# Graph layer on one Trainium2 core: the queue engine's row-by-row fetch of each middle round's last tile is kept in every second round, and GpSimd gathers that tile in the others

### Which function is being tuned?

```python
h = relu(layernorm(x))
# _L0_gnn_ref(h, edge_attr_64, src, dst, ...)
sender_features = nodes[senders]                       # h[src]: one row of 256 for each edge
msg_in = concatenate([sender_features, edges], axis=-1)
messages = msg_in @ W_message
agg = segment_sum(messages, receivers)                 # by dst
h = _layer_norm(relu(agg) + nodes, ln_aggr_scale, ln_aggr_bias)
nodes_out = _relu_mlp_skip(h, [mlp_W0, mlp_W1, mlp_W2], [mlp_b0, mlp_b1, mlp_b2])
nodes_new = _layer_norm(nodes + nodes_out, ln_out_scale, ln_out_bias)
x = x + nodes_new
```

### What does the change do?

The 24 middle rounds are walked in 12 pairs (`TWICE`). In the first round of a pair SP fetches the 128 rows of slot 63 as before. In the second round GpSimd gathers them with one more indirect DMA. The loops of SP and of TensorE have two rounds in their body, and TensorE's wait counts for pairs, rows and edges are those of the new order. SP also reads only 12 rounds' row numbers from `src` ahead of the loop.

```diff
--- before.py
+++ after.py
@@ -41,6 +41,8 @@
     XB, real = XB
 
     ENDS = min(max(real - (NG - 1) * G, 1), G)
+
+    TWICE = (ROUNDS - 2) // 2
     NX = NB // XB
 
 
@@ -350,9 +352,9 @@
                 load_edges(k, 0, k + 1)
             for s in range(XS):
                 sp.wait_ge(h_stored[s], 16 * len(range(s, NX, XS)))
-            for i in range(1, ROUNDS - 1):
+            for i in range(1, ROUNDS - 1, 2):
                 sp.dma_start(row_src[:, i, :], src[0:1, :, i * RT + RT - 1], allow_slow_non_contiguous=True).then_inc(row_src_in, 16)
-            sp.wait_ge(row_src_in, 16 * (ROUNDS - 2))
+            sp.wait_ge(row_src_in, 16 * TWICE)
             row_regs = registers(nc.sync, BY_ROW)
 
             def load_rows(i):
@@ -364,10 +366,12 @@
                         sp.dma_start(ring[lane_at:lane_at + 1, RT - 1, 0:D], h_table[bass.ds(at[q], 1), :]
                                      ).then_inc(rows_in[c], 16)
 
-            with nc.Fori(1, ROUNDS - 1, engines=[mybir.EngineType.SP], hint_back_edge=True) as i:
+            with nc.Fori(0, TWICE, engines=[mybir.EngineType.SP], hint_back_edge=True) as h:
                 for k in range(RG):
-                    load_edges(k, i, i * RG + k + 1)
-                load_rows(i)
+                    load_edges(k, h * 2 + 1, (h * 2 + 1) * RG + k + 1)
+                load_rows(h * 2 + 1)
+                for k in range(RG):
+                    load_edges(k, h * 2 + 2, (h * 2 + 2) * RG + k + 1)
             for k in range(RG):
                 load_edges(k, ROUNDS - 1, (ROUNDS - 1) * RG + k + 1)
             sp.wait_ge(tables, 1)
@@ -411,7 +415,7 @@
                 pool.wait_ge(h_stored[s], 16 * len(range(s, NX, XS)))
             for g in range(RG, NG):
                 pool.wait_ge(group_free, g + 1)
-                gather(g, h_table, landed(g), ENDS if g == NG - 1 else G - 1 if g % RG == RG - 1 and g < NG - RG else G)
+                gather(g, h_table, landed(g), ENDS if g == NG - 1 else G - 1 if g % (2 * RG) == 2 * RG - 1 and g < NG - RG else G)
             pool.wait_ge(tables, 1)
             passes = numbers(nc.gpsimd, registers(nc.gpsimd, 1), whole, 0, NB)[0]
             with nc.gpsimd.If(passes > 1):
@@ -525,11 +529,15 @@
                 open_acc(a)
 
             def group(p, i, k, last_by, tiles=G):
-
-                g = i * RG + k
+                middle = last_by == "SP" or last_by == "GpSimd"
+
+                g = (i * 2 + (1 if last_by == "SP" else 2) if middle else i) * RG + k
                 steered = numbers(nc.tensor, regs, steer_flat, g * W, *[1] * G, G - 1, 1, T)
                 closes, visit = steered[CLOSES], floored(nc.tensor, visit_reg, regs[VISIT])
-                pe.wait_ge(edges_in[k], (p * ROUNDS + i + 1) * 16)
+                if middle:
+                    pe.wait_ge(edges_in[k], (i * 2 + (2 if last_by == "SP" else 3)) * 16)
+                else:
+                    pe.wait_ge(edges_in[k], (p * ROUNDS + i + 1) * 16)
                 pe.wait_ge(onehots, p * NG + g + 1)
                 if last_by == "raw":
                     pe.wait_ge(raw_ready, k + 1)
@@ -537,25 +545,30 @@
                 def rows_of(j):
 
                     rounds = p * ROUNDS + i
+                    h = i
                     slot = k * G + j
                     pair = slot // PT
                     if last_by == "raw":
                         return
                     if slot == RT - 1 and last_by == "SP":
                         for c in range(P // BY_ROW):
-                            pe.wait_ge(rows_in[c], rounds * (16 * BY_ROW))
+                            pe.wait_ge(rows_in[c], (h + 1) * (16 * BY_ROW))
                         return
                     if slot % PT:
                         return
-                    if last_by == "SP" and pair == RG * PAIRS - 1:
-                        pe.wait_ge(gathered[pair], rounds * (16 * (PT - 1)))
+                    if last_by == "SP" or last_by == "GpSimd":
+                        if pair == RG * PAIRS - 1:
+                            before = h * (16 * (2 * PT - 1))
+                            pe.wait_ge(gathered[pair], before + (16 * (PT - 1) if last_by == "SP" else 16 * (2 * PT - 1)))
+                        else:
+                            pe.wait_ge(gathered[pair], h * (2 * 16 * PT) + (16 * PT if last_by == "SP" else 2 * 16 * PT))
                         return
 
                     short = 0
-                    if k == RG - 1 and last_by != "SP":
+                    if k == RG - 1:
                         short = PT - min(max(ENDS - j, 0), PT)
                         if pair == RG * PAIRS - 1:
-                            short += ROUNDS - 2
+                            short += TWICE
                     pe.wait_ge(gathered[pair], rounds * (16 * PT) - short * 16)
 
                 def tile(j):
@@ -591,9 +604,11 @@
 
             for k in range(RG):
                 group(0, 0, k, "raw")
-            with nc.Fori(1, ROUNDS - 1, engines=[mybir.EngineType.PE], hint_back_edge=True) as i:
+            with nc.Fori(0, TWICE, engines=[mybir.EngineType.PE], hint_back_edge=True) as h:
                 for k in range(RG):
-                    group(0, i, k, "SP")
+                    group(0, h, k, "SP")
+                for k in range(RG):
+                    group(0, h, k, "GpSimd")
             for k in range(RG):
                 group(0, ROUNDS - 1, k, "last", ENDS if k == RG - 1 else G)
             with nc.tensor.If(passes < 2):
```

### Where does the old version spend its time?

How to read it: one execution, slowest core, us unless ns; L and a number is a source line. 1 busy time by engine, 2 the same in 40 slices (tenths; PEclk the granted TensorE clock), 3 DMA queues, 4 the chain that set the end, 5 groups by cost and what they waited for, 6 DMA issues and landing times.

```text
span 2146.2 us, 41742 instructions
## 1 busy us (share of the span) xinstructions
PE 1641.7 (76%) x6722; PEld 1116.6 (52%) x6723; DVE 959.4 (45%) x4118; ACT 401.0 (19%) x1191; POOL 1568.9 (73%) x1645
## 2 busy tenths in 40 slices
PE   0169769769767887788788887888888788888786
PEld 0047547547545655555455555555555455545454
DVE  7865445335334433344343444434343434434345
ACT  4851112112111111111111111111111111111112
POOL 7447777777777777777777777777777777777772
PEclk9979889889888989999998999989999999999999
DMA  8995646655664665566466466466466456556551
GB/s 332 345 213 166 165 133 178 170 152 155 165 167 132 174 167 157 143 171 175 126 174 168 133 167 172 136 163 173 131 171 166 140 159 172 155 143 170 146 156 56
DMA packets 369199, 356.14 MB, mean 166 GB/s; under 512 B 256288, under 2 KB 312672, under 8 KB 369152
## 3 DMA queue, kind: packets, MB, share of 16 engines
q0 software_dynamic: 78576, 214.67, 35.5%
q1 hardware_dynamic: 232672, 88.13, 16.8%
q10 hardware_dynamic: 57904, 52.85, 8.0%
HBM read 329.01 MB, written 26.48 MB: 166 GB/s over the span
## 4 chain that ended last, share of the span: by engine, by line
POOL 44%; issue 21%; SPq 20%; PE 7%; DMA 3%; ACT 3%; DVE 1%; DVEq 0%; ACTq 0%; POOLq 0%
POOL ring L396 44%; SPq L364 14%; SPq L302 3%; PE acc_banks L563 2%; SPq L317 1%; PE agg_bank L447 1%; DMA xs<-x 1%; ACT xs L695 1%; ACT ring L695 1%; SPq L303 1%; DMA ring<-h_table,src_all 1%; PE agg_bank L452 1%; PE y_bank L435 1%; PE z_bank L435 1%; PE acc_banks L571 1%
## 5 line engine op out<-in xcount | busy, mean ns | idle before, releaser
L396 POOL DMA_INDIRECT ring<-h_table,src_all x1573 | 1504.0, 956 | 519.9 <-issue 474.9
L563 PE MATMUL acc_banks<-ring,onehot 128*128 128x320 f32 x3322 | 1074.0, 471 | 376.1 <-DMA ring<-h_table,src_all 244.4
L563 PEld LDWEIGHTS acc_banks<-ring,onehot 128*128 128x128 f32 x3322 | 640.0, 203 | 766.3 <-issue 583.9
L1094 DVE TENSOR_SCALAR onehot<-iota,dst_rel 128x128 f32<-128x128 f32 x1664 | 350.8, 296 | 293.2 <-PE acc_banks L563 274.0
L752 DVE TENSOR_TENSOR visit_rows<-agg_bank,visit_rows 128x256 f32<-128x256 f32 x98 | 41.6, 424 | 805.8 <-PE agg_bank L452 793.3
L611 ACT ACTIVATE uT<-z_bank,fp 128x128 f32<-128x128 f32 x196 | 78.9, 453 | 1282.5 <-PE z_bank L441 1282.5
L447 PE MATMUL agg_bank<-wm,ST 128*128 128x256 f32 (+1 forms) x582 | 171.3, 417 | 0.0
L447 PEld LDWEIGHTS agg_bank<-wm,ST 128*128 128x128 f32 (+1 forms) x582 | 111.9, 205 | 60.6 <-issue 41.8
L617 ACT ACTIVATE r_bank<-y_bank,fp 128x128 f32<-128x128 f32 x196 | 58.6, 337 | 288.5 <-PE y_bank L435 285.6
L452 PE MATMUL agg_bank<-wl,u 128*128 128x256 f32 x392 | 110.7, 405 | 0.0
L435 PEld LDWEIGHTS y_bank<-u,wl 128*128 128x128 f32 x784 | 102.9, 192 | 5.1
(11 more groups left out here) (168 smaller groups left out, 1033.7 us busy)
## 6 DMA issues: line engine op xcount, KB each, us to landing
ring<-edges SPq DMA_DIRECT2D x208, 256.0 KB, 6.3
ring<-h_table SPq DMA_DIRECT2D x3072, 1.0 KB
ring<-h_table,src_all POOLq DMA_INDIRECT x1573, 2.8
xs<-x SPq DMA_DIRECT2D x14, 896.0 KB, 9.2
h_table<-xs SPq DMA_DIRECT2D x14, 896.0 KB, 5.6
h_in<-h_table ACTq DMA_DIRECT2D x98, 128.0 KB
visit_rows<-h_table ACTq DMA_DIRECT2D x98, 128.0 KB
visit_rows<-x ACTq DMA_DIRECT2D x98, 128.0 KB
```

Source lines behind the costliest of these rows:

```text
L396: nc.gpsimd.indirect_dma_start(out=ring[:, g % RG * G + j, 0:D], out_offset=None, in_=rows, in_offset=bass.IndirectOffsetOnAxis(ap=src_all ...
L563: return nc.tensor.matmul(acc_of(at), onehot[:, (k % OG) * G + j, :], ring[:, k * G + j, :], start=False, stop=True, skip_group_check=True)
L1094: op = nc.vector.tensor_scalar(onehot[:, ((k + AHEAD) % OG) * G + j, :], iota[:, :], dst_rel[:, bass.ds((g + AHEAD) * G + j, 1)], None, AL ...
```

### How fast was the old version?

| | before |
|---|---|
| median time of 3 runs | 2150.71 us (2147.26 to 2151.82) |
| time of the profiled execution | 2148.07 us |
| its span in the trace | 2146.2 us |
| mean granted TensorE clock | 0.916 |
| PE busy | 1641.7 us, 76% |
| GpSimd (POOL) busy | 1568.9 us, 73% |
| DVE busy | 959.4 us, 45% |
| ACT busy | 401.0 us, 19% |

### Faster or slower?

New time over old: 1.0049, so close to no change.

| | before | after |
|---|---|---|
| median, 10 runs each | 2148.35 us | 2158.62 us |
| range | 2143.03 to 2152.29 us | 2155.79 to 2163.05 us |
| time of the profiled execution | 2148.07 us | 2159.23 us |
| its span | 2146.2 us | 2157.4 us |
| mean granted TensorE clock | 0.916 | 0.943 |

The ratio is 1.0049, 95% interval 1.0037 to 1.0061: 10.3 us slower by the medians.

A forecast was written before the change was run, and what follows sets the result against it. The prediction took GpSimd, issuing gathers back to back, to bound the middle rounds: 2150.7 us + 15.0 for 12 more gathers - 2.0 for recovered waits and shorter gathers = 2163.7 us, range 2157 to 2169; slower 0.90.

The forecast's parts named there:

- the starting value: Time of the kernel before from which the forecast sum starts: 2150.7 us.
- the very term of the forecast: Middle rounds: 12 gathers added to GpSimd, which sets the pace, cost 12 x 1.254 us = 15.0 us, all on the path.
- SP's lateness does not reach GpSimd: Middle rounds: the ring gives GpSimd a round of lead, so SP's 128 single-row transfers a round do not visibly hold it back.
- The strongest way out that the forecast named: Contention with SP's transfers stretches gathers by 10 ns or more; halving them returns 15.7 us, time stays 2150 us; same 0.07.
- the 2 us taken off for recovered waits and shorter gathers: GpSimd: shorter waits for TensorE and slightly shorter gathers beside fewer SP transfers together give back 2 us.
- The waits of GpSimd for TensorE that the forecast summed to 4.0 us: First third: GpSimd's waits for TensorE except one of 13.8 us, single 0.3 us intervals; at most 17.8 - 13.8 = 4.0 us return.

### Why the prediction came out right, and where its sum was off

The forecast was slower, 2163.7 us or 13.0 us above the kernel before; measured were 10.3 us, at a ratio of 1.0049 (1.0037 to 1.0061), and 10.3 us again in a second set of runs (ratio 1.0047, 1.0033 to 1.006). The time, 2158.62 us, lies in the stated range of 2157 to 2169 us, near its lower end: 2.4 of the 5.1 us between forecast and result are the starting value, a median of 3 runs (2150.7 us) where 10 runs gave 2148.35 us.

The main cause. GpSimd sets the pace of the middle rounds, and the change gives it 12 more gathers. Two kernels that differ only in 24 gathers, without any rows from SP, took 2176.28 and 2146.21 us: 30.1 us, or 1.253 us for each gather, all of it on the time. Twelve cost 15.0 us by that, the very term of the forecast (12 x 1.254 us, read from 319 gathers in 400 us). The last digit of that agreement is luck, since the 30.1 us are known to some 4 us only (an estimate from the intervals of the two ratios). The changed kernel with its 12 gathers left out and nobody fetching those tiles lay 5.4 us below the kernel before, where the changed kernel lay 10.3 us above: 15.7 us for the 12. In traces of both kernels from one chip, GpSimd's gathers and the gaps before them grew by 11.2 + 3.8 = 15.0 us.

SP's relief is worth little if anything. The forecast said that SP's lateness does not reach GpSimd, since a ring of 8 groups lies between them. It held: SP's waits for free groups rose from 90.1 to 956.0 us, TensorE did 748 matmuls instead of 672 between 200 and 400 us, and GpSimd 160 gathers instead of 159. TensorE's waits for SP's rows shrank from 117.2 to 15.7 us, and its waits for gathered tiles grew by 89.5 us. With SP's rows half dropped and wholly dropped, and nobody gathering them, the kernel took 2146.18 and 2146.21 us: the last 1536 single-row transfers cost 0.0 us. The strongest way out that the forecast named, that contention with these transfers stretches each gather by 10 ns, is refuted: among kernels with paired loops on one chip, the mean gather is 958 ns without any of the transfers and 959 ns with all 3072, which is 1508.8 - 1506.5 = 2.3 us over all 1573 gathers. The forecast also priced that way out too high. If all 3072 transfers stretched a gather by 10 ns, halving them would be worth about half of its 15.7 us; to return 15.7 us the stretch would have to be some 20 ns.

The step that was mis-sized is the 2 us taken off for recovered waits and shorter gathers; 15.0 - 10.3 = 4.7 us were missing. The waits of GpSimd for TensorE that the forecast summed to 4.0 us were no waits to recover: each is 0.3 us long, like the gap before every other gather, and that gap was 0.305 us on average before (494.1 us in 1621) and after (499.4 us in 1639). The largest piece that did come back stood in no term of the sum. From VectorE's last operation to the end it took 5.3 us before and 2.8 us after, and 5.1 and 2.6 us in a second pair: 2.5 us each time. It does not come from the share of the work. With the loops alone rewritten in pairs, and SP and GpSimd doing all that they did before, this end took 2.6 us, and the kernel ran 2.8 us faster than before (ratio 0.9985, 0.9976 to 0.9994). All five kernels with paired loops have 2.6 to 3.1 us there. The kernel before loads more program code after VectorE's last operation than the changed kernel (3 packets against 1 in the instruction queue), two of them when the data of the last store have stopped moving. Of the other kernels with paired loops, those with 1 packet there have 2.6 us to the end, and the two in which SP fetches no rows have 2 packets and 2.9 and 3.1 us. That these loads are what holds up the end is inferred from this order and their place in the traces.

Open is the rest, 2.2 us of the 4.7, and it is not clear of noise. The intervals of the two ratios leave 8.0 to 13.1 us and 7.1 to 12.9 us for the change, and 15.0 - 2.5 = 12.5 us lies in both. Two traces of the kernel before differ by 3.9 us in the sum of its gathers alone (1504.0 and 1507.9 us). The changed kernel without the 12 gathers lay 5.4 us below the kernel before, 2.7 us more than the loops alone gave; their intervals (0.9957 to 0.9979 and 0.9976 to 0.9994) overlap. Halving SP's rows may be worth up to that much, and taking the other half away gave nothing. The kernel with the loops alone in pairs also loads more program code as it runs (114 packets against 33), which may be part of the 2.7 us. Which engine loads the code at the end, and why the longer program loads less there, was not tried either.

How the trace was to be read. The chain of waits gave SP 20% of the span before the change, and 2% after, which invites the belief that relieving SP pays. It follows one releaser at each step, and where TensorE waits for SP while GpSimd works on with no more than its usual gap, it shows one of two paths of nearly the same length. The same program traced a second time showed 12% for SP and 50% for GpSimd instead of 20% and 44%. What decided was the list of GpSimd's own waits: no real gap between gathers from 147 us to its last gather.

### What carries over to other kernels?

Before work is moved from a helper queue to an engine, look for the engine's own idle time: GpSimd had none, so every gather moved to it cost its full pitch (1.253 us), and 866 us of spare time gained on SP were worth at most the 2 to 3 us that the runs leave open. Count as recoverable only waits that are longer than the engine's usual gap. A few microseconds of a change in a program's form can sit after the last store, so compare the ends of two traces apart from the part that was changed.

### What did the runs show of the hardware?

Gathers are not all of one length: most take 0.94 to 0.95 us, and about one in ten takes 1.0 to 1.2 us. SP's transfers do not do it, as the means above show. VectorE's one-hot operations go with it: between 800 and 1600 us of the kernel after, 98% of the 63 gathers longer than 1.0 us overlap a one-hot operation, and 16% of the 561 that took 0.95 us or less do. With no SP rows at all it is 99% of 85 and 13% of 533. A one-hot operation that is running 0.15 us after a gather's start tells the long ones apart better still: in the kernel with no SP rows that holds for 99% of them and 6% of the short ones, in the kernel after for 87% and 11%. The timeline of the kernel after, of VectorE and then of GpSimd:

```profile
1127.85 0.48 DVE L803 SCALAR_TENSOR_TENSOR o<-visit_rows,rstd 128x256 f32<-128x256 f32 x1
1128.25 1.65 DVE L1109 TENSOR_SCALAR onehot<-iota,dst_rel 128x128 f32<-128x128 f32 x8
1130.24 1.66 DVE L1109 TENSOR_SCALAR onehot<-iota,dst_rel 128x128 f32<-128x128 f32 x8 [0.34 <-PE acc_banks L576]
```

```profile
1127.83 0.95 POOL L400 DMA_INDIRECT ring<-h_table,src_all  x1 [0.30 <-issue]
1129.09 1.04 POOL L400 DMA_INDIRECT ring<-h_table,src_all  x1 [0.30 <-issue]
1130.43 0.95 POOL L400 DMA_INDIRECT ring<-h_table,src_all  x1 [0.30 <-issue]
1131.69 1.02 POOL L400 DMA_INDIRECT ring<-h_table,src_all  x1 [0.30 <-issue]
```

The gathers at 1129.09 and 1131.69 start inside a burst of one-hots and are longer. The one at 1130.43 starts inside a burst too, and one begins while that at 1127.83 runs, and neither is longer, so the overlap is nearly needed and not sufficient. That it is the cause is an inference; no run moved the one-hots.

The Trainium skill, "SBUF — State Buffer", section "Who interferes with whom", says that `tensor_scalar` can enter VectorE's 2-port modes when its operands meet certain conditions, and that an operation in such a mode contends with GpSimd for a shared port pair, where the second to issue is fully blocked. The same section says that DMA transfers use ports of their own, separate from those of the engines. By that rule SP's transfers should leave the gathers as they are, and the one-hots could stretch them. The traces agree with the first (959 against 958 ns). With the second they agree in the pattern (98% against 16%), while most long gathers are only 0.06 to 0.12 us longer than the usual 0.95 us and some that overlap a one-hot are not longer at all. No run here shows whether the one-hots ran in a 2-port mode.
